# Reordering the hand-over into a memory stage, and unrolling four double steps per loop turn, in a three-stage macaron kernel

### What does this kernel compute?

```python
def ffn(x, W_r, W_k, W_v, mu_r, mu_k):
    x_prev = x shifted by one token, zero at the front
    xr = mu_r * x + (1 - mu_r) * x_prev
    xk = mu_k * x + (1 - mu_k) * x_prev
    r = sigmoid(xr @ W_r.T)
    return r * (square(relu(xk @ W_k.T)) @ W_v.T)

def memory(x, Wk, bk, Wv, bv, ln_g, ln_b, Wo, bo):
    keys = quaternions of x @ Wk.T + bk, each divided by max(its norm, 1e-12)
    values = quaternions of x @ Wv.T + bv
    memory = cumsum(quat_mul(values, keys), axis=tokens)
    retrieved = quat_mul(memory, quat_conj(keys)) / sqrt(position)
    return x + (layernorm(retrieved) * ln_g + ln_b) @ Wo.T + bo

def reference(x, ...):                       # x: (2, 4096, 256) float32
    x = x + 0.5 * ffn(layernorm(x), ...)
    x = x + memory(layernorm(x), ...)
    x = x + 0.5 * ffn(layernorm(x), ...)     # the same weights as in the first
    return x
```

### Which lines change?

- `rounds` takes the number of double steps in one turn: 4 in the memory on VectorE, GpSimd and TensorE, 2 in the FFNs on these, 1 on ScalarE. The FFNs' loops start at the third double step instead of the second.
- In the FFNs, ScalarE runs the relus ahead of the next normalize in the first three blocks of a stage (before, in the first two).
- `x_gain` has a function and a semaphore of its own, behind `x_shift`.
- At the border ScalarE makes the second normalized pair before it loads the Sqrt table, and the third before it evicts the second; TensorE transposes the second pair before the last value matmuls; VectorE computes the second key sum before the last block's statistics.

```diff
-def rounds(engine, n, before, peel, body):
+def rounds(engine, n, before, peel, body, at_once):
...
     for done in range(before):
         body(done, has(done, peel))
-    with engine.Fori(before, n - peel) as j:
-        body(j, has(before, peel))
+    assert (n - peel - before) % at_once == 0
+    if at_once == 1:
+        with engine.Fori(before, n - peel) as j:
+            body(j, has(before, peel))
+    else:
+        with engine.Fori(0, (n - peel - before) // at_once) as k:
+            for i in range(at_once):
+                body(k * at_once + (before + i), has(before, peel))
...
# VectorE, FFN and memory
-                    rounds(dve, NJ, 1, 2, lambda j, has: body(...))
+                    rounds(dve, NJ, 2, 2, lambda j, has: body(...), 2)
-                    rounds(dve, NP, 2, 2, lambda j, has: body(...))
+                    rounds(dve, NP, 2, 2, lambda j, has: body(...), 4)
...
-                    nc.vector.tensor_scalar(x_gain[:, :, first:end], x_rstd[:, :, first:end], 1.0, None, ALU.add)
                     nc.vector.scalar_tensor_tensor(x_shift[:, :, first:end], x_moments[:, :, first:end, 0], -1.0,
                                                    x_rstd[:, :, first:end], ALU.mult, ALU.mult).then_inc(m["x_scales_done"], 1)
+
+                def x_gains(first, end):
+                    nc.vector.tensor_scalar(x_gain[:, :, first:end], x_rstd[:, :, first:end], 1.0, None,
+                                            ALU.add).then_inc(m["x_gain_done"], 1)
...
                     bind(0, 0, 1)
+                    x_scales(1, CT, NT - CT)
+                    x_gains(CT, NT - CT)
+                    key_sum(0, 1)
                     meanwhile()
-                    key_sum(0, 1)
                     key_inverse(0, 1)
...
                             x_scales(2, NT - CT, NT)
+                            x_gains(NT - CT, NT)
...
+            x_gains(0, CT)
             x_variance(1, CT, NT - CT)
             first_inverse()
             last_gating()
 
             def other_layernorms():
-                x_scales(1, CT, NT - CT)
                 memory_stats(NJ - 1, 1)
...
# ScalarE, FFN
-                        second = has(b, -1) and not has(b, -2)
-                        if has(b, 2) and not first and not second:
+
+                        keys_first = not has(b, -3)
+                        if has(b, 2) and not keys_first:
                             normalize(j + 1, b)
...
                             relu(j, b, 1)
                         if first:
                             first_relu()
-                        if first or second:
-                            normalize(1, b)
+                        if has(b, 2) and keys_first:
+                            normalize(j + 1, b)
...
# ScalarE, border
                 def first_keys():
                     keep_moments(NJ - 1, 0)
+                    normalize(0, 1)
                     load_table(ACT.Sqrt)
                     key_square(0, 0)
                     key_norm(0, 0)
                     x_std_of(0, CT, NT - CT)
+                    act.wait_ge(m["x_gain_done"], 1)
                     add_normalized(0, 0)
-                    normalize(0, 1)
+                    normalize(1, 0)
                     evict_xT(0, 1)
                     add_normalized(0, 1)
                     key_square(0, 1)
                     key_norm(0, 1)
-                    normalize(1, 0)
                     keep_moments(NJ - 1, 1)
                     keep_bias()
-                    act.wait_ge(m["x_scales_done"], 2)
+                    act.wait_ge(m["x_gain_done"], 2)
...
# GpSimd
-                    rounds(pool, NJ, 1, 2, body)
+                    rounds(pool, NJ, 2, 2, body, 2)
-                rounds(pool, NP, 2, 2, body)
+                rounds(pool, NP, 2, 2, body, 4)
...
# TensorE
-                    rounds(pe, NJ, 1, 2, lambda j, has: body(...))
+                    rounds(pe, NJ, 2, 2, lambda j, has: body(...), 2)
...
                     pe.wait_ge(m["xnT_done"], 1)
                     project_and_bias(keys, 0, m["K_done"])
+                    transposes(0, 1)
...
                         nc.tensor.matmul(memory[b], upto[:, :], zeros[:, :], start=True, stop=True, skip_group_check=True)
-                    transposes(0, 1)
                     pe.wait_ge(m["xnT_done"], 2)
...
-                    rounds(pe, NP, 2, 2, lambda j, has: body(j, has, next_transposes, warm))
+                    rounds(pe, NP, 2, 2, lambda j, has: body(j, has, next_transposes, warm), 4)
```

More of the change, by code:

```diff
@@ L236, in macaron @@
         ffn_sems = [{n: sem(f"f{i}_{n}") for n in FFN_SEMS} for i in range(2)]
-        MEM_SEMS = ["x_st_done", "x_mv_done", "x_moments_done", "x_var_done", "x_power_done", "x_std_done", "x_rstd_done", "x_scales_done", "st_done", "mv_done", "std_done", "rstd_done", "xn_done", "T_done", "xnT_done",
+        MEM_SEMS = ["x_st_done", "x_mv_done", "x_moments_done", "x_var_done", "x_power_done", "x_std_done", "x_rstd_done", "x_scales_done", "x_gain_done", "st_done", "mv_done", "std_done", "rstd_done", "xn_done", "T_done", "xnT_done",
                     "res_done", "K_bias_done", "V_bias_done", "K_done", "V_done", "ksq_done", "ksum_done", "above_done", "knorm_done",
@@ L558, in steps @@
                           first_difference_done=lambda: None, first_mixed=lambda: None):
-                    rounds(dve, NJ, 1, 2, lambda j, has: body(j, has, first_variance, first_scales, first_squared,
-                                                              first_difference_done, first_mixed))
+                    rounds(dve, NJ, 2, 2, lambda j, has: body(j, has, first_variance, first_scales, first_squared,
+                                                              first_difference_done, first_mixed), 2)
                 def last_gating():
@@ L729, in steps @@
                 def steps(next_stats, next_scales, next_keys):
-                    rounds(dve, NP, 2, 2, lambda j, has: body(j, has, next_stats, next_scales, next_keys))
+                    rounds(dve, NP, 2, 2, lambda j, has: body(j, has, next_stats, next_scales, next_keys), 4)
                 def last_moments():
@@ L738, in last_scales @@
                     ln_inverse(NP - 1, 1)
-                return x_variance, x_scales, first_inverse, first_bind, steps, store_x, last_moments, last_scales
+                return x_variance, x_scales, x_gains, first_inverse, first_bind, steps, store_x, last_moments, last_scales
             first_stats, stats_of, memory_stats, ffn_steps, last_gating, _, begin = ffn(0)
-            x_variance, x_scales, first_inverse, first_bind, mem_steps, store_x, last_moments, last_scales = mem()
+            x_variance, x_scales, x_gains, first_inverse, first_bind, mem_steps, store_x, last_moments, last_scales = mem()
             scales_by_root, first_difference, first_mix_key, first_mix_receptance = begin
@@ L892, in steps @@
                 def steps(last_begins=lambda: None, last_keyed=lambda: None, first_relu=lambda: None):
-                    rounds(act, NJ, 1, 2, lambda j, has: body(j, has, last_begins, last_keyed, first_relu))
+                    rounds(act, NJ, 2, 2, lambda j, has: body(j, has, last_begins, last_keyed, first_relu), 1)
                 def root(b):
@@ L1048, in body @@
                         if has(b, -3) and not has(b, -4):
-                            act.wait_ge(m["x_scales_done"], 3)
+                            act.wait_ge(m["x_gain_done"], 3)
                         if has(b, 3):
@@ L1053, in steps @@
                 def steps(next_root, next_normalize, next_evict):
-                    rounds(act, NP, 2, 2, lambda j, has: body(j, has, next_root, next_normalize, next_evict))
+                    rounds(act, NP, 2, 2, lambda j, has: body(j, has, next_root, next_normalize, next_evict), 1)
                 return first_normalize, evict_xT, first_keys, steps, std, ret_normalize, evict_nT
@@ L1403, in steps @@
                 def steps(first_keyed, first_received, last_keyed=lambda: None, last_received=lambda: None):
-                    rounds(pe, NJ, 1, 2, lambda j, has: body(j, has, first_keyed, first_received, last_keyed, last_received))
+                    rounds(pe, NJ, 2, 2, lambda j, has: body(j, has, first_keyed, first_received, last_keyed, last_received), 2)
                 return transposes, transposes_by_tile, early_transposes, steps
```

### Where does the old version spend its time?

One profiled execution on the slowest core, in us unless ns is written; L12 is line 12 of the kernel. 1 busy time (PEld: TensorE's weight loads), 2 busy tenths in 40 slices (PEclk: granted clock), 3 DMA queues, 4 the chain that ended last, 5 costly groups with the idle time before them and its releaser, 6 DMA issues.

```text
span 634.9 us, 12143 instructions
## 1 busy us (share of the span) xinstructions
PE 607.8 (96%) x3284; PEld 513.9 (81%) x3285; DVE 561.6 (88%) x1160; ACT 466.9 (74%) x858; POOL 530.6 (84%) x616
## 2 busy tenths in 40 slices
PE   6999999999987999999999999998889899999997
PEld 4888898989866787778778777877668789898896
DVE  6999999998878999999999999999988778787773
ACT  5767677776567888888888888887467767777662
POOL 1788989887748999999999999998938898888863
PEclk9999999999998999999999999999999999999999
DMA  8740000000000000000000000000001111010111
GB/s 236 246 149 2 0 0 0 0 0 1 2 1 1 0 3 0 0 0 0 0 0 0 0 0 0 0 0 1 0 2 35 34 66 66 33 66 33 67 67 66
DMA packets 19272, 18.65 MB, mean 29 GB/s; under 512 B 1328, under 2 KB 19248, under 8 KB 19248
## 3 DMA queue, kind: packets, MB, share of 16 engines
q1 hardware_dynamic: 19248, 18.36, 9.1%
HBM read 9.97 MB, written 8.39 MB: 29 GB/s over the span
## 4 chain that ended last, share of the span: by engine, by line
PE 46%; POOL 27%; issue 19%; ACT 4%; DVE 3%; POOLq 1%; ACTq 0%; DVEq 0%
PE bank L1295 24%; PE bank L1343 16%; POOL rhalf L289 7%; POOL ret L296 6%; POOL kact L278 5%; POOL bhalf L271 4%; PE bank L1316 4%; POOL bhalf L269 1%; ACT xn L825 1%; POOL xr_lo L1152 1%; POOL rhalf L287 1%; PE bank L1286 1%; PE bank L1479 1%; PE bank L1362 1%; POOL xk_lo L303 0%
## 5 line engine op out<-in xcount | busy, mean ns | idle before, releaser
L1343 PE MATMUL bank<-wffn,kact 128*128 128x256 f32 x512 | 117.0, 382 | 3.3 <-DVE kact L427 3.3
L1423 PE MATMUL bank<-wkv,m_xnT 128*128 128x256 f32 x480 | 117.9, 389 | 2.1 <-ACT m_xnT L953 2.1
L1423 PEld LDWEIGHTS bank<-wkv,m_xnT 128*128 128x128 f32 x480 | 89.9, 192 | 24.2 <-ACT m_xnT L953 8.5
L1343 PEld LDWEIGHTS bank<-wffn,kact 128*128 128x128 f32 x512 | 95.0, 190 | 16.0 <-DVE kact L427 3.7
L303 POOL TENSOR_TENSOR xk_lo<-xk,xk_hi 128x1024 fp32r<-128x1024 f32 x30 | 71.0, 2368 | 40.4 <-ACT xk_hi L841 40.3
L1159 POOL TENSOR_TENSOR res<-res,gating_buffers 128x1024 f32 (+1 forms) x31 | 74.6, 2406 | 12.8 <-DVE gating_buffers L434 12.5
L645 DVE TENSOR_TENSOR xn<-bank,khat 128x1024 f32<-128x1024 f32 x64 | 77.7, 1216 | 2.1
L645 DVE TENSOR_TENSOR gating_buffers<-bank,khat 128x1024 f32<-128x1024 f32 x64 | 77.4, 1211 | 0.0
L1152 POOL TENSOR_TENSOR xr_lo<-xr,xr_hi 128x1024 fp32r<-128x1024 f32 x30 | 71.1, 2370 | 1.5
L1479 PE MATMUL bank<-wo_centred,normedT 128*128 128x256 f32 x256 | 66.3, 388 | 4.9 <-DVE res L682 2.1
L1295 PE MATMUL bank<-wffn_hi,xr_hi 128*128 128x256 f32 x240 | 67.4, 281 | 0.0
(11 more groups left out here) (143 smaller groups left out, 1597.6 us busy)
## 6 DMA issues: line engine op xcount, KB each, us to landing
res<-x SPq DMA_DIRECT2D x15, 512.0 KB, 4.2
out<-res SPq DMA_DIRECT2D x15, 512.0 KB, 2.9
res<-x SPq DMA_DIRECT2D x2, 256.0 KB, 2.9
out<-res SPq DMA_DIRECT2D x2, 256.0 KB, 2.1
wffn<-w_k SPq DMA_DIRECT2D x1, 256.0 KB, 5.0
wffn<-w_r SPq DMA_DIRECT2D x1, 256.0 KB, 5.7
wo<-w_o SPq DMA_DIRECT2D x1, 256.0 KB, 6.0
wffn<-w_v SPq DMA_DIRECT2D x1, 256.0 KB, 6.3
```

Of the source, the lines that this page charges most:

```text
L1343: last = nc.tensor.matmul(dst[:, i, :], x[:, f, i * P:(i + 1) * P], wffn[:, w, f, :], start=f == 0, stop=f == FC - 1)
L1423: last = nc.tensor.matmul(dst[:, i, :], m_xnT[:, f, i * P:(i + 1) * P], wkv[:, f, col:col + D], start=False, stop=f == FC - 1, skip_group_ ...
```

### How fast was the old version?

| | before |
|---|---|
| median of 3 runs (lowest to highest) | 636.75 us (635.14 to 639.82) |
| the profiled execution, and its span | 636.66 us, 634.9 us |
| granted TensorE clock over the span | 0.997 |
| PE, DVE, POOL, ACT busy | 607.8, 561.6, 530.6, 466.9 us |
| chain that ended last | PE 46%, POOL 27%, issue 19%, ACT 4%, DVE 3% |
| PE idle ahead of the value matmuls (L1343), for kact | 3.3 us in two waits |
| PE and DVE busy in 60 to 100 us (first FFN) | 40.00 and 37.99 us |
| PE and DVE busy in 174 to 200 us (border) | 20.98 and 18.36 us |
| PE and DVE busy in 300 to 400 us (memory) | 99.37 and 97.33 us |

### What was predicted before the run?

TensorE without gaps in most of both FFNs, VectorE full in the memory, GpSimd close behind, so gains only at waits. 636.75 - 1.8 + 0.5 - 0.9 - 0.3 = 634.2 us, range 631.0 to 637.6.

### Faster or slower?

The kernel needs nearly the same time, 0.4% less.

| | before | changed |
|---|---|---|
| median of 8 runs each (lowest to highest) | 638.11 us (635.14 to 639.82) | 635.56 us (632.74 to 636.55) |
| the profiled execution, and its span | 636.66 us, 634.9 us | 636.50 us, 634.8 us |
| PE, DVE, POOL, ACT busy | 607.8, 561.6, 530.6, 466.9 us | 610.9, 561.3, 530.9, 467.2 us |
| PE idle ahead of the value matmuls, for kact | 3.3 us | 1.4 us |

The changed kernel takes 0.996 of the time before (95% interval 0.9943 to 0.9978), 2.55 us less at the medians (638.11 - 635.56), and at 0.9978 still 1.4 us less. The kernel before was timed again beside it, which moved its median from 636.75 to 638.11 us.

The account below looks back on a forecast made before the run.

Parts of the forecast that it names:

- Relus, second FFN: Third block: relu ahead of the normalize that waits for its shift removes TensorE's 1.8 us wait for kact (squared relu).
- Relus, first FFN: Third block: same reordering gains 0, as VectorE reaches the square straight from the mix with the relu ready.
- Border: Entry to the memory: statistics between second key's sum and inverse exceed VectorE's 0.90 us idle; inverse some 0.5 us later, +0.5.
- the step that the second key's sum starts as before: Border: earlier transposes and the eviction give back the early normalize's 1.08 us, so this sum starts near 186 us as before.
- Turns: Loop ends: nine of twelve in the memory go, 0.9 us saved behind khat (normalized key); FFNs save 0.3 us.

Follow-up runs that it names:

- the border alone: Kernel before with only the border into the memory re-ordered on ScalarE, VectorE and TensorE; 637.88 us, 1.0004 of the time before.
- the turns alone: Kernel before with only longer loop turns on VectorE, GpSimd and TensorE (four double steps in the memory, two in the FFNs); 637.61 us, 1.0004.
- relus alone: Kernel before with only ScalarE's FFN order changed, relus ahead of normalize in the first three blocks; 635.32 us, 0.9967 of the time before.
- the relus put back: Changed kernel with only ScalarE's old FFN order restored, normalize ahead of relus from the third block on; 637.00 us, 0.9997 of the time before.

### Why was the prediction right, and which terms were off?

The main cause of the 2.55 us is one reordered pair of instructions on ScalarE, felt in one block. In the third block of the second FFN ScalarE stood 2.25 us at a normalize that waited for its shift from GpSimd, with two relus behind it (in the changed kernel both start before that shift is there, at 493.60 and 495.00 us against 495.46 us); VectorE waited 2.04 us for them and TensorE 1.82 us for VectorE. With this reordering alone, the value matmuls of that block start 9.96 us behind those of the block before, where it was 11.95 us. The kernel before with it alone took 0.9967 of its time (0.9955 to 0.9978; 2.1 us), and the changed kernel without it stood at 0.9997 (0.9985 to 1.0010). The change as a whole stood at 0.9960 (0.9943 to 0.9978).

Point by point:

- Relus, second FFN, forecast -1.8 us from TensorE's wait. Right, and a little small: 1.99 us in the trace of the reordering alone, 1.97 us in the changed kernel. The rest beyond the 1.82 us of idle time was not followed further.
- Relus, first FFN, forecast 0. The step held: VectorE reached the square straight from the mix, so a relu that is ready sooner has no taker. From block 2 to block 3 the trace shows 11.59 us before, 11.47 us with the reordering alone, 11.31 us in the changed kernel and 11.44 us in the changed kernel without it, so that the reordering is worth some 0.1 us there (0.12 and 0.13 us). TensorE still waits 1.17 us there.
- Border, forecast +0.5 us, because the last block's statistics now lie between the second key's sum and its inverse. The mechanism was there: the inverse starts straight behind the statistics, with no wait for the norm. The size was too large, because the step that the second key's sum starts as before did not hold: with the border alone it started 0.53 us earlier, counted from block 9 of the first FFN, in part since the statistics no longer stand ahead of it (it had begun 0.27 us behind the end of the square that it reads, and in the changed kernel begins 0.04 us behind it). So the inverse started 0.25 us later and the second khat came 0.22 us and the third 0.27 us later, and the kernel took 1.0004 of its time (0.9992 to 1.0016). Moving the early normalize ahead of the table load set the first khat back by 1.02 us, and by the second khat 0.80 us of it were back; that the earlier transposes and the eviction did this is argued and was not tried by itself.
- Turns, forecast -1.2 us, the term that was mis-sized most: four double steps in a turn alone measured 1.0004 (0.9993 to 1.0016). The forecast read one gap, 0.13 us behind khat against 0.03 us elsewhere, and took nine of twelve such ends for saved. The gap does shrink to 0.04 us. But 0.07 us come back within the same double step, from the aggregate through the key sum to the next addition (0.70 us against 0.63 us), so that a double step goes from 17.10 to 17.07 us only, the whole loop of the memory gains 0.24 us, and the double step behind the loop gives 0.18 us of it back. Of the FFNs, forecast at -0.3 us from blocks read as 10.02 to 10.08 us apart (they lie 9.97 to 10.08 us apart in the first FFN), the first gains 0.19 us. In the second, inside the first double step of the loop, VectorE started 0.49 us behind the copy that it waits for, against 0.13 us, which set TensorE back by about 0.35 us (with the turns alone, block 5's value matmuls came 0.53 us ahead of the kernel before and block 6's 0.18 us); why is open.
- Sum: 634.2 us was forecast, terms of -2.5 us under a kernel that was then timed at 636.75 us. The measured 635.56 us lie in the stated range of 631.0 to 637.6 us and are 2.55 us under 638.11 us, the kernel's median beside it. That the two differences agree so closely is chance: the terms of the forecast were -1.8, +0.5, -0.9 and -0.3, while the parts alone measured -2.1 us and, for border and turns, nothing beyond their intervals of about 0.8 us either way. The three parts alone come to 0.9975 of the time before (0.9967 x 1.0004 x 1.0004), 1.6 us, where the whole has 0.996; the difference lies inside the intervals. Whether border and turns help one another is not settled, but the granted clocks on record hint at it. An estimate by a straight line through all 78 runs with a clock on record (one slope, 3.9 us more for 0.01 less) puts the kernels, at equal clock and each to about 0.2 us, at -2.1 us (relus alone), +0.1 us (border alone), -0.1 us (turns alone), -0.8 us (border and turns together, the changed kernel with ScalarE's old order) and -2.8 us (the whole change). Border and turns together ran at a lower clock, 0.993 on average against 0.995 before, which takes most of that 0.8 us out of the medians; whether the lower clock belongs to them was not tried.

The trace of the changed kernel alone would have misled: its span, 634.8 us, is that of the kernel before. In that execution the first key matmuls took 1.54 us longer and the last double steps of the memory lost 1.5 us, both while TensorE ran at its lower clock. Two other runs, each with a granted clock of 1.000 over its span, took 635.14 us before and 632.74 us changed: 2.40 us.

### What carries over to other kernels?

When an in-order engine serves both the present step and the next one, put the work whose input is ready and whose reader is waiting ahead of the work that waits for another engine, and look at every block of the ramp by itself, since the queue is still short there: the steady blocks of this kernel never showed that wait. A gap at a loop's end is worth what the whole period loses by it, so compare periods and not the gap. When the expected gain is a third of a per cent, line two traces up instruction by instruction before comparing their spans, and compare runs at equal granted clock.

### What did the runs show of the hardware?

The granted clock of TensorE differed between executions in stretches of the same code. The border was the old one both in the kernel before and in the one with the turns alone. From 188 to 200 us the kernel before was granted 0.86, with 0.50 (1.2 GHz) from 192 to 194 us, and the other 1.00 (2.4 GHz). Busy times by stretch, before and then with the turns alone:

```profile
190.00:192.00 2.00, 1.09 (x4) 0.88 (x4) 2.00 (x3) 2.00 (x5) 0.99 (x2) 0.67 0.00 0
192.00:194.00 2.00, 2.00 (x6) 1.61 (x5) 1.19 (x2) 0.40 (x1) 2.00 (x4) 0.50 0.00 0
```

```profile
188.00:200.00 12.00, 7.84 (x38) 5.61 (x36) 10.03 (x12) 8.45 (x18) 8.48 (x13) 1.00 0.00 0
```

From the second khat to the third it was 9.38 us before and 8.21 us there: 1.17 us for the clock. In the kernel before TensorE had been busy 1.31 of the 4 us ahead of the drop (186.7 to 190.7 us). The Trainium skill, "TensorE: Matmul & The Clock Gate", section "Part 1: The HAM clock gate", says that the point at which the clock rises at the start of a kernel varies from run to run. These traces show it for falls inside the kernel too: at the border the clock fell 1.7 us behind the second khat before, 3.0 us behind it in the changed kernel, and not at all with the turns alone. Three such places (the first key matmuls 1.54 us, the border 1.17 us, the memory's end 1.5 us) are each as large as most terms of this study, and stretches like these go with the 4 us between the lowest and the highest run of one kernel: in 30 runs of the kernel before, 0.01 less granted clock goes with 3.8 us more (correlation -0.93), from 635.14 us at 1.000 to 639.09 us at 0.990. The drop at the memory's end was in the changed kernel and in the one with the relus put back, and in none of the relus, the border and the turns alone; whether border and turns together bring it about or chance does stays open.

A small VectorE operation can take as long as a large GpSimd one that runs beside it. The timeline of GpSimd and VectorE ahead of the border, before and then in the changed kernel:

```profile
165.92 2.37 POOL L1152 TENSOR_TENSOR xr_lo<-xr,xr_hi 128x1024 fp32r<-128x1024 f32 x1
166.41 1.91 DVE L595 TENSOR_SCALAR x_gain<-x_rstd 128x8 f32<-128x8 f32 x1
```

```profile
167.32 2.37 POOL L1166 TENSOR_TENSOR xr_lo<-xr,xr_hi 128x1024 fp32r<-128x1024 f32 x1
167.81 1.90 DVE L601 SCALAR_TENSOR_TENSOR x_shift<-x_moments,x_rstd 128x8 f32<-128x8 f32 x1
```

`x_gain` of 8 columns took 1.91 us before, to within 0.03 us of the end of GpSimd's 2.37 us subtract, and 0.14 us in the changed kernel, where it had moved away from it. There the `x_shift` behind it, 0.15 us before, took 1.90 us in its place, and the normalize that reads it waited 1.58 us, against 1.66 us. Taking the first operation off the path freed nothing; TensorE was busy for all of 160 to 172 us in both, so that it cost nothing there either.
